# A reordering of the first batch's weight splitting, of the K norm and of the probability buffers, with weight loads moved to the queue of the transposes, in a cross-attention and ternary FFN kernel

## What was changed

Weight statistics are sums of squares for all chunks (maxima for K and K image are gone), in smaller groups. Fourteen of the 24 high halves of weights are made by GpSimd. The order of raw loads, splits and stores is another. Square roots on ScalarE with VectorE reciprocals become powers of -0.5 on GpSimd. The K norm is computed for keys as four columns, put on diagonals and spread over the partitions by TensorE. Exponentials and probabilities have rings of 6 buffers each. In the core, SyncE issues the weight loads between its transposes, on one queue.

```diff
-        buf = sb("buf", [P, 8, 512], F32)
+        ring = sb("ring", [P, 12, 512], F32)
+        buf = ring[:, 0:8, :]
         bufa = buf[:, 0:4, :]
         bufb = buf[:, 4:8, :]
         pt = sb("pt", [P, 2, 2 * NT, S], F16)
-        wide = sb("wide", [P, 4, 512], F32)
-        p16 = wide[:, :, :].bitcast(F16)
-        rtmp = wide[:, 1:4, :]
+        wide = ring[:, 8:12, :]
+        diag = wide[:, 1, :]
...
+        RING = 6
+
+        def exps(n):
+            return ring[:, n % RING, :]
+
+        def probs(n):
+            return ring[:, RING + n % RING, :].bitcast(F16)
...
-        SPLIT_FREE = {4: 4, 5: 8, 6: 12, 7: 16, 8: 20, 9: 20, 12: 24, 13: 24, 16: 28, 17: 28, 20: 32, 21: 32}
-        AFTER_Q = [[2], [3, 4], [5], [6, 7]]
-        AFTER_K = [[8, 9, 10, 11], [12, 13, 14, 15], [16, 17, 18, 19], [20, 21, 22, 23]]
+                  (WK, 2, 0), (WKI, 2, 1), (WV, 2, 4), (WVI, 2, 5), (WK, 3, 2), (WKI, 3, 3), (WV, 3, 4), (WVI, 3, 5),
+                  (WO, 0, 4), (WO, 1, 5), (WV, 0, 0), (WVI, 0, 1), (WO, 2, 4), (WO, 3, 5), (WV, 1, 2), (WVI, 1, 3)]
+        SPLIT_FREE = {(WK, 0): 4, (WKI, 0): 8, (WK, 1): 12, (WKI, 1): 16, (WK, 2): 20, (WKI, 2): 20, (WK, 3): 24,
+                      (WKI, 3): 24, (WV, 0): 28, (WVI, 0): 28, (WV, 1): 32, (WVI, 1): 32}
+        POOL_HIGH = [(WKI, 0), (WKI, 1), (WV, 2), (WVI, 2), (WKI, 2), (WV, 3), (WVI, 3), (WKI, 3), (WO, 0), (WO, 1),
+                     (WV, 0), (WVI, 0), (WO, 2), (WO, 3)]
+        ACT_HIGH = [(WQ, 0), (WQ, 1), (WQ, 2), (WQ, 3), (WK, 0), (WK, 1), (WK, 2), (WK, 3), (WV, 1), (WVI, 1)]
...
@@ SyncE @@
+                sp.wait_ge(s_qk, 32 * b + 16)
+                load(WKI, 1)
                 sp.wait_ge(s_tern, 2 * b)
                 sp.dma_start_transpose(f_turned.rearrange("p (m r) -> p m r", r=P), f_tern).then_inc(s_ttr, 16)
-                sp.wait_ge(s_qk, 32 * b + 16)
-                load(WKI, 1)
-                sp.wait_ge(s_ttr, 16 * b)
-                sp.dma_start(ffn_t[w, :, :], f_turned).then_inc(s_tst, 16)
                 sp.wait_ge(s_qk, 32 * b + 20)
                 load(WK, 2)
                 load(WKI, 2)
+                sp.wait_ge(s_ttr, 16 * b)
+                sp.dma_start(ffn_t[w, :, :], f_turned).then_inc(s_tst, 16)
...
+            def weights(b, u):
+
+                if u == 0:
+                    if b == 0:
+                        for t in (0, 1):
+                            sp.wait_ge(s_wst[t], 16 * [e[2] for e in SPLITS].count(t))
+                    sp.wait_ge(s_v, 16 * b + 4)
+                    load(WV, 2)
+                    load(WVI, 2)
+                if u == 5:
+                    if b == 0:
+                        for t in (2, 3):
+                            sp.wait_ge(s_wst[t], 16 * [e[2] for e in SPLITS].count(t))
+                    sp.wait_ge(s_v, 16 * b + 8)
+                if u == 12:
+                    sp.wait_ge(s_v, 16 * b + 12)
+                if u == 28:
+                    sp.wait_ge(s_v, 16 * b + 16)
+                for u0, w0, c0, w1, c1 in ((5, WV, 3, WVI, 3), (12, WO, 0, WO, 1), (28, WO, 2, WO, 3)):
+                    if u == u0:
+                        load(w0, c0)
+                    if u == u0 + 2:
+                        load(w1, c1)
+                if b < NB - 1:
+                    if u == 44:
+                        sp.wait_ge(s_op, 16 * b + 4)
+                    if u == 60:
+                        sp.wait_ge(s_op, 16 * b + 8)
+                    for u0, c in ((44, 0), (60, 1)):
+                        if u == u0:
+                            load(WQ, c)
...
+                    weights(b, u)
...
-                    if u == 36 and b < NB - 1:
+                    if u in (36, 38) and b < NB - 1:
                         sp.wait_ge(s_smm, NU * b + 16)
-                        load_x_raw(b + 1)
+                        load_x_raw(b + 1, (u - 36) // 2)
...
-                    sp.dma_start_transpose(pt[:, h % 2, :, i * P:(i + 1) * P], p16[:, n % 4, :])\
+                    sp.dma_start_transpose(pt[:, h % 2, :, i * P:(i + 1) * P], probs(n))\
...
@@ GpSimd @@
+            def split_high(w, c):
+
+                col = split_wait(pool, w, c)
+                pool.tensor_scalar(split_target(made(w, c) - 1, 0), source(w, c)[0], sw[:, col:col + 1], None,
+                                   ALU.mult).then_inc(s_wph, 1)
+
+            def layernorm_root(b):
+
+                pool.wait_ge(s_lvar, b + 1)
+                pool.tensor_tensor(lnr[:, 1, :], lnag[:, :, 1], minus_half[:, :], ALU.pow).then_inc(s_sql, 1)
+
+            def norm_root(r, count):
+
+                pool.wait_ge(s_ssr, count)
+                pool.tensor_tensor(r[:, 1, :], r[:, 0, :], minus_half[:, :], ALU.pow).then_inc(s_sqn, 1)
...
+                    if b and j in (9, 11, 13, 14):
+                        add_bias(b, (9, 11, 13, 14).index(j))
+                    if b == 0 and j == 3:
+                        split_high(WV, 2)
+                        split_high(WVI, 2)
+                        split_high(WKI, 2)
+                        statistics(G_V3)
                     if b == 0 and j == 7:
-                        pool.wait_ge(s_ast, 8)
-                        statistics(24, 26, RADD)
+                        split_high(WV, 3)
+                        split_high(WVI, 3)
+                        split_high(WKI, 3)
+                        statistics(G_O01)
...
@@ ScalarE @@
-                    act.wait_ge(s_plo, NU * b)
+                    act.wait_ge(s_pv, H * b)
...
-                    if j == 7:
-                        act.wait_ge(s_ssr, 2 * b + 1)
-                        act.activation(rq[:, 1, :], rq[:, 0, :], ACT.Sqrt).then_inc(s_sqn, 1)
...
-                act.activation(rtmp[:, 1, :], rtmp[:, 0, :], ACT.Sqrt).then_inc(s_sqn, 1)
...
-            def weights(b, s):
-
-                if s == 3:
-                    if b == 0:
-                        for t in range(6):
-                            act.wait_ge(s_wst[t], 16 * [e[2] for e in SPLITS].count(t))
-                    act.wait_ge(s_v, 16 * b + 4)
-                    load(WV, 2)
-                    load(WVI, 2)
...
-                        if n >= 4:
-                            act.wait_ge(s_pt[(n - 4) % 8], 16 * ((n - 4) // 8 + 1))
-                        act.activation(p16[:, n % 4, 0:N_IMG], buf[:, n % 8, 0:N_IMG], ACT.Copy,
+                        if n >= RING:
...
@@ VectorE @@
-            def chunk_max(w):
-
-                for c in range(NC):
-                    chunk, loaded, value = source(w, c)
-                    col = STAT_COL[w, c]
-                    dve.wait_ge(loaded, value)
-                    dve.tensor_reduce(stat[:, col:col + 1], chunk, AX.XY, ALU.max, apply_absolute_value=True)\
-                       .then_inc(s_dst, 1)
...
+            def newton(r):
+
+                step(dve.tensor_tensor(r[:, 2, :], r[:, 1, :], r[:, 1, :], ALU.mult))
+                step(dve.tensor_tensor(r[:, 2, :], r[:, 2, :], r[:, 0, :], ALU.mult))
+                step(dve.tensor_scalar(r[:, 2, :], r[:, 2, :], -0.5, 1.5, ALU.mult, ALU.add))
+                step(dve.tensor_tensor(r[:, 3, :], r[:, 2, :], r[:, 1, :], ALU.mult))
+
             def q_norm(b):
 
                 dve.wait_ge(s_sqn, 2 * b + 1)
-                step(dve.reciprocal(rq[:, 2, :], rq[:, 1, :]))
-                step(dve.tensor_tensor(rq[:, 3, :], rq[:, 2, :], rq[:, 2, :], ALU.mult))
-                step(dve.tensor_tensor(rq[:, 3, :], rq[:, 3, :], rq[:, 0, :], ALU.mult))
-                step(dve.tensor_scalar(rq[:, 3, :], rq[:, 3, :], -0.5, 1.5, ALU.mult, ALU.add))
-                step(dve.tensor_tensor(rq[:, 2, :], rq[:, 3, :], rq[:, 2, :], ALU.mult))
-                step(dve.tensor_scalar(rq[:, 2, :], rq[:, 2, :], sc[:, 12:13], float(DH) ** -0.5, ALU.mult, ALU.mult))
+                newton(rq)
+                step(dve.tensor_scalar(rq[:, 2, :], rq[:, 3, :], sc[:, 12:13], float(DH) ** -0.5, ALU.mult, ALU.mult))
+
+            def k_norm_sum(b):
+
+                dve.wait_ge(s_ssq, 2 * b + 2)
+                dve.tensor_scalar(rk[:, 0, :], bank[4][:, 0:NT], 1.0 / INNER, EPS_RMS, ALU.mult, ALU.add)\
+                   .then_inc(s_ssr, 1)
 
             def k_norm(b):
 
-                dve.wait_ge(s_ssq, 2 * b + 2)
-                dve.tensor_scalar(rtmp[:, 0, :], bank[4], 1.0 / INNER, EPS_RMS, ALU.mult, ALU.add).then_inc(s_ssr, 1)
                 dve.wait_ge(s_sqn, 2 * b + 2)
-                step(dve.reciprocal(rkb, rtmp[:, 1, :]))
-                step(dve.tensor_tensor(rtmp[:, 2, :], rkb, rkb, ALU.mult))
-                step(dve.tensor_tensor(rtmp[:, 2, :], rtmp[:, 2, :], rtmp[:, 0, :], ALU.mult))
-                step(dve.tensor_scalar(rtmp[:, 2, :], rtmp[:, 2, :], -0.5, 1.5, ALU.mult, ALU.add))
+                newton(rk)
+                for t in range(NT):
+                    ins = dve.tensor_scalar(diag[:, t * P:(t + 1) * P], ident[:, :], rk[:, 3, t:t + 1], None, ALU.mult)
+                ins.then_inc(s_kdg, 1)
+
```

(131 more changed lines are left out.)

306 lines of the change are left out of this document (141 added, 165 removed).

## The computation

```python
x = x + xattn(layernorm(x), ctx, q_w, q_b, k_w, ...)
#   q = rms_norm(x @ q_w + q_b, nq_s)                 over all 2048 columns
#   k_txt, k_img = rms_norm(ctx[text] @ k_w + k_b, nkt_s), rms_norm(ctx[img] @ ki_w + ki_b, nki_s)
#   v_txt, v_img = ctx[text] @ v_w + v_b, ctx[img] @ vi_w + vi_b
#   out = softmax(q k_txt' / sqrt(128)) v_txt + softmax(q k_img' / sqrt(128)) v_img
#   return out @ o_w + o_b
x = x + ffn(layernorm(x), w1, w2, w3)                 # activations to 8 bits, weights to -1, 0, 1
```

## Where the time went without the edit

| | |
|---|---|
| time, median of 3 runs | 1524.51 us (1521.91 to 1525.73) |
| the profiled execution: time, span | 1511.81 us, 1510.0 us |
| TensorE busy | 1242.2 us (82%) |
| VectorE busy | 1120.5 us (74%) |
| ScalarE busy | 923.5 us (61%) |
| GpSimd busy | 494.1 us (33%) |
| granted TensorE clock, mean | 0.931 |
| bytes moved by DMA | 249.60 MB, 165 GB/s |

### Profiler output for the unedited kernel

One profiled execution on the slowest core, in us unless ns is written; L12 is line 12 of the kernel. 1 busy time (PEld: TensorE's weight loads), 2 busy tenths in 40 slices (PEclk: granted clock), 3 DMA queues, 4 the chain that ended last, 5 costly groups with the idle time before them and its releaser, 6 DMA issues.

```text
span 1510.0 us, 22397 instructions
## 1 busy us (share of the span) xinstructions
PE 1242.2 (82%) x6431; PEld 630.3 (42%) x6447; DVE 1120.5 (74%) x2965; ACT 923.5 (61%) x2080; POOL 494.1 (33%) x1002
## 2 busy tenths in 40 slices
PE   2867349889996997899969879899888888978887
PEld 1335214334444743343548323334574333434443
DVE  4887667889766587898664858895836787958885
ACT  4469836767365665674556646764754675737774
POOL 0221103445322143452221434541313344524442
PEclk9988779999998998999989989999989898999999
DMA  9256757788665548887645497877364878760000
GB/s 356 119 212 250 270 215 173 158 180 153 152 211 151 204 131 177 160 174 160 226 131 216 116 181 151 179 138 224 108 240 126 171 145 144 133 238 37 33 30 35
DMA packets 343424, 249.60 MB, mean 165 GB/s; under 512 B 290673, under 2 KB 307697, under 8 KB 328210
## 3 DMA queue, kind: packets, MB, share of 16 engines
q1 hardware_dynamic: 337576, 208.37, 53.5%
q10 hardware_dynamic: 5738, 39.92, 8.5%
HBM read 138.91 MB, written 36.86 MB: 116 GB/s over the span
## 4 chain that ended last, share of the span: by engine, by line
PE 25%; DVE 22%; issue 15%; DMA 13%; ACT 8%; POOL 3%; DVEq 0%; POOLq 0%; ACTq 0%; SPq 0%
DMA pt<-wide 13%; PE psum L1720 8%; PE psum L1722 7%; PE psum L1721 7%; DVE wide L1556 5%; ACT buf L1036 4%; DVE buf L1540 2%; POOL snmax L772 2%; DVE qt L1664 2%; DVE qt L1635 1%; PE psum L1936 1%; DVE qt L1662 1%; DVE rob L1401 1%; DVE xres L1510 1%; DVE smax L1540 1%
## 5 line engine op out<-in xcount | busy, mean ns | idle before, releaser
L1036 ACT ACTIVATE buf<-buf,snmax 128x257 f32<-128x257 f32 (+1 forms) x512 | 254.6, 499 | 95.5 <-POOL snmax L772 95.4
L1720 PE MATMUL psum<-xc,ws 128*128 128x255 f16 (+2 forms) x768 | 243.4, 317 | 81.1 <-issue 35.9
L1721 PE MATMUL psum<-xc,ws 128*128 128x255 f16 (+2 forms) x768 | 243.4, 317 | 0.0
L1722 PE MATMUL psum<-xc,ws 128*128 128x255 f16 (+2 forms) x768 | 243.2, 317 | 0.0
L1540 DVE CUSTOM_DVE_ANT_0 buf<-psum,rob,rq 128x257 f32<-128x257 f32 (+1 forms) x512 | 224.9, 476 | 1.5 <-PE psum L1722 1.5
L1556 DVE SCALAR_TENSOR_TENSOR wide<-buf,srp,wide 128x257 f16<-128x257 f32 (+1 forms) x512 | 223.3, 479 | 0.4 <-ACT wide L1046 0.3
L1046 ACT ACTIVATE wide<-buf,srp 128x257 f16<-128x257 f32 x256 | 128.1, 500 | 98.3 <-DMA pt<-wide 98.0
L782 POOL TENSOR_SCALAR wide<-buf,srec 128x255 f16<-128x255 f32 x256 | 138.8, 542 | 149.7 <-DMA pt<-wide 129.6
L772 POOL TENSOR_SCALAR snmax<-smax 128x2 f32<-128x2 f32 x256 | 82.8, 324 | 215.4 <-DVE smax L1540 211.7
L1720 PE MATMUL psum<-kt,qt 128*128 128x512 f16 x256 | 101.7, 397 | 54.1 <-DVE smax L1540 53.0
L1720 PEld LDWEIGHTS psum<-xc,ws 128*128 128x128 f16 x768 | 77.7, 101 | 123.9 <-issue 78.7
(11 more groups left out here) (266 smaller groups left out, 2717.4 us busy)
## 6 DMA issues: line engine op xcount, KB each, us to landing
ws<-w_split SPq DMA_DIRECT2D x42, 1024.0 KB, 6.6
ws<-w_split ACTq DMA_DIRECT2D x38, 1024.0 KB, 6.2
w_split<-ws SPq DMA_DIRECT2D x16, 1024.0 KB, 5.0
w_split<-pt SPq DMA_DIRECT2D x8, 1024.0 KB, 11.0
vt<-in_L_ffn_w_dram SPq DMA_DIRECT2D x8, 704.0 KB, 9.2
ffn_t<-vt SPq DMA_DIRECT2D x3, 1408.0 KB, 7.3
qt<-in_L_xattn_q_w_dram SPq DMA_DIRECT2D x8, 512.0 KB, 9.5
vt<-in_ctx_dram SPq DMA_DIRECT2D x4, 1024.0 KB, 6.0
```

The lines of the kernel that those rows point to most:

```text
L1036: e = act.activation(buf[:, n % 8, c0:c1], buf[:, n % 8, c0:c1], ACT.Exp, bias=snmax[:, n % 8, k:k + 1], accum_out=ssum[:, n % 8, k:k + 1])
L1720: pe.matmul(dst, lh, rh, start=first, stop=False)
L1721: pe.matmul(dst, lh, rl, start=False, stop=False)
L1722: return pe.matmul(dst, ll, rh, start=False, stop=last)
```

## Forecast, written ahead of the run

Different things bound three stages: ScalarE and VectorE taking turns in batch 0's head, VectorE's steps in the K norm, VectorE broken by starved stretches in the core. 1524.5 - 22 - 14 - 32 = 1456 us, range 1412 to 1496.

## Timing with the edit

New time over old: 0.9387, so faster.

The changed kernel takes 1430.38 us (median, 1430.22 to 1431.4) against 1524.36 us (1521.91 to 1525.73) measured with it: a ratio of 0.9387 (95% interval 0.937 to 0.9403), 94.0 us faster. Before, the profiled execution was one of the quicker ones, 12.6 us under its median by its own time.

What follows compares the result with a forecast made beforehand.

Steps and rivals of the forecast that it cites:

- 32 us for the cores: Cores of four batches: six buffers instead of four give transposes two slots more, saving 8 us per batch, 32 us.
- 14 for the K norm: K norm, once per batch: columns of four and a TensorE spread replace 512-column steps, saving about 3.5 us each, 14 us.
- 22 for batch 0's head: Head of batch 0: chunk maxima leave VectorE and fourteen high halves go from ScalarE to GpSimd, 22 us saved.
- three starved stretches per batch: Core: three stretches where transposes share DMA engines with weight loads leave VectorE 2.30, 4.57 and 2.29 us busy; about 15 us per batch.
- two chunks in a row: Core's start: two consecutive chunks still hold the queue despite six buffers; 8 us per batch counted, of about 15.
- The 46 us of removed work: Batch 0's head: about 18 us of maxima off VectorE and 28 us of high halves off ScalarE; only 22 counted saved.
- The rival: Cores: about ten chunks per batch each idle TensorE 3 us, losing 120 us, giving 1608 us; slower by over 0.3%: 0.07.

## Looking back

### Why the time came out inside the range, and which steps behind it were wrong

The forecast was 1456 us (1412 to 1496) and the kernel took 1430.38 against 1524.36 us. The direction and the range held, but two large errors of opposite sign stand behind it: counted were 32 us for the cores, 14 for the K norm and 22 for batch 0's head. The cores gained 62.5 us more than counted and the head came out 66.3 us worse, so that the total came as close as it did was in part luck.

**Main cause of the gain: the cores no longer wait for DMA transposes.** Before, ScalarE and GpSimd stood 98.0 and 129.6 us before their probability steps for a buffer whose transpose had not landed; after, 3.4 us of it are left for GpSimd and at most 1.5 for ScalarE. The four cores (first to last score maximum) fell from 646.4 to 551.9 us. What went is VectorE's idle time there, 114.9 us before and 20.8 after, beside 531 us of work in both. That more buffers remove such waits was forecast; the shared queue had been counted only as a risk. The runs show that both gain: with both the two extra buffers and the move of the weight loads undone in the changed kernel the cores took 622.5 us, with either one put in 571.9 (six buffers) and 581.0 (loads on the transposes' queue), with both 551.9. Two more probability buffers alone in the old kernel made it 54 us faster (1453.8 against 1507.9 us beside it).

**Core, counted 32 us, measured 94.5: the mis-sized term.** The count took three starved stretches per batch as 15 us and let only half of them go. Both halves of this were too small. The three slices of 8 us showed 14.8 us of idle VectorE, but over the whole core it was idle for 26.4 us in that batch and for 28.7 us in the mean of the four, in shorter waits beside them; and 82% of it went, not half. That the low clock behind a wait (0.57 in the slice that followed the first) cost anything more is not shown: VectorE's waits put down to TensorE are 1.5 us in all four cores before. After the change no slice within batch 1's core has a clock below 1.00. The fear that two chunks in a row still hold the queue at the core's start was the wrong discount: the first five transposes of each batch land after at most 4.8 us. With the other loads spaced on the shared queue the longest landing of a transpose fell from 13.5 to 8.9 us, and six buffers leave two slots more until a buffer is wanted, which covers nearly all of it. Of the 94.5 us the buffers and the loads explain 70.6; the other 24 us (646.4 to 622.5) came with the rest of the change or lie within the spread between executions, and no run took them apart.

In the trace the probability transposes of all batches landed like this before and after (us, min/median/max):

```profile
DMA to landing us min/median/max: 3.0/3.2/13.5
```

```profile
DMA to landing us min/median/max: 3.0/3.3/8.9
```

The rule in the Trainium skill (DMA: Bandwidth & Descriptors, Queues, rings and completion order) is that each DMA engine takes the queues that have work in turns, a packet at a time. By that rule a transpose on one queue shares every engine with loads on another; that fits the runs in so far as, with 4 buffers and paired chunks, moving the loads from the other queue to its own cut the cores from 622.5 to 595.4 us, though a part of that may be the issuing that left ScalarE (13.5 us in the four cores). Spacing the chunks by two slots gave 21.1 us without any change of queue (601.4 us). In what order the engines took the packets no trace here shows.

**Batch 0's head, counted 22 us gained, measured 44.3 us lost: a failed step.** It was said that GpSimd would take a high half of 2048 columns in 4 us, from its cast of 512 columns at 1014 ns, and that most of the relief to ScalarE and VectorE would come through. The instruction that the diff uses is not that cast: it took 5.4 us, fourteen times, 77 us. Ten times in the stage GpSimd stood still for 5.8 to 10.7 us between a reduction over partitions and a product or a power, 72.5 us in all, where the old kernel has no such wait. And three of VectorE's low halves took 5.8 us and not 2.3, where a product ran on GpSimd beside them. With the fourteen halves given back to ScalarE, at 2.0 us each, the first maximum came at 185.0 us and not at 270.1, and the kernel took 1344.8 us, 0.892 of the kernel before beside it. So GpSimd's part costs 85.1 us and turned a gain into a loss; how much of it is the products, the standing still and VectorE's slow steps, no run took apart. The rest of the reordering gains 40.8 us (225.8 to 185.0). The 46 us of removed work that had been added up do not explain that: 28 of them are the high halves that ScalarE has back in that run, which leaves the 18 us of maxima. What else changed in that head, the order of loads, splits and stores above all, had been given no price, and no run took it apart. The Trainium skill (GPSIMD Engine Reference, Engine selection) gives elementwise work to VectorE and says that operations with one input run at roughly line rate on GpSimd; the first half agrees with this trace, the second does not: 5439 ns for 2048 columns on GpSimd stand against 2.35 us on VectorE for a low half with two inputs, where nothing slowed it.

**K norm, counted 3.5 us per batch: right in two of three, 2.5 us in the third.** From the last sum of squares to the first maximum it is 13.2 us before and 9.6 after in batches 2 and 3, 12.1 and 9.6 in batch 1: 9.6 us for the three stretches in which it can be told apart.

**What was left out: the order of loads in the heads of batches 1 to 3.** The stretches between cores shrank by 30.9 us, of which the K norm has 9.6. The diff put the second K image chunk ahead of the transpose of ternary weights, and nothing was counted for it. TensorE's wait of 11.7 to 12.4 us in each of the three heads ahead of that chunk went, and a wait of 4.2 to 4.4 us ahead of the next chunk took its place: 23 us less, about the 21.3 us that remain. With this order alone undone the changed kernel spans 47.3 us more (1476.9 us), all of it between the cores. That is more than 21.3, because the long wait now meets the q norm's power on GpSimd, which the change placed inside the K tiles: GpSimd stands still for 10.50 us there (7.69 in the changed kernel), and TensorE has to wait once more, 5.1 to 5.5 us per batch, for the last sum of squares. That reading is the trace's, and no run moved the power elsewhere.

**The rival.** That each chunk on the shared queue would hold TensorE for 3 us (1608 us) did not happen: with the loads moved there and mostly spaced, and nothing else, the cores shortened by 41.5 us (622.5 to 581.0).

### What to carry to other kernels

Where a fixed ring stands between a producer and a transfer with a long tail of landing times, look at the longest landing and not at the median (3.3 us here, 13.5 at most): either more buffers or shorter interruptions by other transfers cut the wait, and together they give less than their sum. Price work that moves to another engine by that engine's row for the same instruction, add what it costs to change instructions there, and give it back when the measured price is higher than the idle time it was to fill: here 14 halves on GpSimd cost 85 us. Add up an engine's idle time over the whole stage and not from its worst slices, which here held 15 of 26 us. A forecast that is right in total should still be compared stage by stage, since this one counted 62 us of gain too few in one place and 66 too many in another.

### What the runs showed of the hardware

- GpSimd stood still for 5.8 to 10.7 us between a reduction over partitions and a product by a scalar or a power (at once or with casts between), ten times in 210 us; with the fourteen products gone two such waits of 8.48 and 9.21 us remained in that stage. Casts alternate with reductions in the kernel before without one.
- A TENSOR_SCALAR of 128x2048 from fp32 to f16 took 5.44 us on GpSimd against 2.03 us for the same step as an activation on ScalarE. VectorE's two-input step of the same size took 2.35 us alone. The three that started just behind a GpSimd product took 5.75 to 5.82 us, each to about 0.4 us past that product's end.
- Transposes of 128x1024 f16 landed after 3.0 us at best; with paired 1 MB loads on the other queue after up to 13.5 us (16.0 us with six buffers), with most loads spaced on their own queue after up to 8.9 us.
